# Another order of the stages of a hybrid block, with the warm-up products spread between the last pair's stages

### What does this kernel compute?

```python
def reference(x, ...):                       # x is (8, 512, 128), float32
    x = x + ssm(layernorm(x))                # 8 heads, head dim 64, state 128
    x = x + ffn(layernorm(x))                # ternary 128 x 128 weight
    x = x + attention(layernorm(x))          # over the 8 batches, 16 heads of 8
    return x + ffn(layernorm(x))

def ssm(x):
    u, sel = x @ in_proj_w.T, x @ sel_proj_w.T          # sel holds B, C, dt, lambda, theta
    dt, lam = softplus(sel_dt + dt_bias), sigmoid(sel_lam)
    B, C = rotate(B, cumsum(dt * theta)), rotate(C, cumsum(dt * theta))
    h[t] = alpha[t] * h[t-1] + beta[t] * u[t-1] B[t-1] + lam[t] * dt[t] * u[t] B[t]   # in order of t
    y[t] = h[t] C[t]
    return rmsnorm(y) @ out_proj_w.T
```

### Which lines change?

The list of stages is put in another order; no stage is added or dropped, and every engine's code for a stage is as before. The list below is cut: its first lines (pairs 0 and 1) and its last (the last pair and the attention) are shown, minus the order before, plus the order after. Among the moved stages are: `turn 0 1` (from ahead of `fill 7` to behind `fill 11`), `sum 0 1 0` (from between `u 1 1` and `u 1 2` to behind `z 1 3`), `rope 0 0` (from behind `weigh 0 3` to ahead of `weigh 0 1`), `project 3` (now behind four `warm`), `qkv_turn 3` (now behind `warm 7`), `late_query 0` (from ahead of `norm 0` to behind `weigh_values 0`) and `weigh_values 3` (now behind `residual 0`). Between `qkv_turn 3` and `qkv 3` the TensorE list has four `warm` where it had five.

```diff
 STAGES = """
-fill 0; fill 1; fill 2; fill 3; fill 4; stats 0 0; stats 0 1; fill 5; turn 0 0; fill 6; turn 0 1; fill 7; fill 8; center_us; fill 9; fill 10;
-fill 11; u 0 0; u 0 1; center_bc 0; u 0 2; u 0 3; stats 1 0; stats 1 1; u 0 4; center_bc 1; u 0 5; u 0 6; u 0 7; dt_a 0; center_bc 2; dt_b 0; dt_c 0;
-beta 0; z 0 0; alpha 0; stats 2 0; center_bc 3; z 0 1; z 0 2; stats 2 1; sums 0; angles 0; turn 1 0; z 0 3; weights 0; cosines 0; weigh 0 1;
-turn 1 1; weigh 0 2; u 1 0; u 1 1; band 0; sum 0 1 0; u 1 2; u 1 3; sum 0 2 0; u 1 4; u 1 5; weigh 0 3; sum 0 1 1; rope 0 0; u 1 6; u 1 7; sum 0 3 0;
-z 1 0; dt_a 1; dt_b 1; dt_c 1; z 1 1; beta 1; z 1 2; z 1 3; turn 2 0; alpha 1; turn 2 1; weigh 0 4; sum 0 2 1; sum 0 3 1; u 2 0; u 2 1; turn_own 0 0;
...
-qkv 0; sum 3 6 1; turn_own 3 1; ffn_turn 1; band 3; ffn_in 1; sum 3 6 0; scores 3; weigh 3 7; ffn 1; states 2; sum 3 7 0; sum 3 7 1; qkv_turn 1;
-carried 2; qkv 1; early 0; sum_out 3 1; states 3; turn_y 2; values 3; carried 3; project 2; ffn_in 2; ffn_turn 2; turn_y 3; ffn 2; project 3; warm 0;
-ffn_turn 3; qkv_turn 2; ffn_in 3; ffn 3; qkv 2; qkv_turn 3; warm 1; warm 2; warm 3; warm 4; warm 5; qkv 3; warm 6; early 1; early 2; warm 7; warm 8;
-warm 9; warm 10; warm 11; warm 12; warm 13; warm 14; warm 15; warm 16; warm 17; late_keys 0; soft 0; late_query 0; norm 0; weigh_values 0; warm 18;
-warm 19; warm 20; warm 21; warm 22; warm 23; warm 24; warm 25; warm 26; warm 27; warm 28; warm 29; warm 30; soft 1; weigh_values 1; norm 1;
-weigh_values 2; att_sum 0; weigh_values 3; att_sum 1; residual 0; att_sum 2; residual 1; last_turn 0; last_turn 1; last 0; residual 2; att_sum 3;
-warm 31; last 1; residual 3; last_turn 2; last 2; last_turn 3; last 3; warm 32; warm 33; warm 34; warm 35; warm 36; warm 37; warm 38; warm 39;
+fill 0; fill 1; stats 0 0; fill 2; stats 0 1; fill 3; fill 4; fill 5; turn 0 0; center_us; fill 6; fill 7; fill 8; fill 9; fill 10; fill 11;
+turn 0 1; u 0 0; u 0 1; u 0 2; u 0 3; center_bc 0; u 0 4; u 0 5; u 0 6; center_bc 1; u 0 7; dt_a 0; dt_b 0; center_bc 2; z 0 0; dt_c 0; alpha 0;
+beta 0; z 0 1; stats 1 0; stats 1 1; center_bc 3; sums 0; stats 2 0; stats 2 1; z 0 2; z 0 3; turn 1 0; angles 0; turn 1 1; u 1 0; u 1 1; weights 0;
+rope 0 0; cosines 0; weigh 0 1; u 1 2; u 1 3; u 1 4; u 1 5; u 1 6; u 1 7; weigh 0 2; dt_a 1; dt_b 1; weigh 0 3; turn 2 0; turn 2 1; dt_c 1; z 1 0;
+z 1 1; z 1 2; z 1 3; sum 0 1 0; sum 0 1 1; sum 0 2 0; sum 0 2 1; weigh 0 4; weigh 0 5; beta 1; band 0; turn_own 0 0; alpha 1; sum 0 3 0; rope 0 1;
+u 2 0; u 2 1; u 2 2; sum 0 3 1; sum 0 4 0; sum_out 0 0; weigh 0 6; weigh 0 7; sums 1; angles 1; stats 3 0; sum 0 5 0; u 2 3; u 2 4; turn_own 0 1;
...
+qkv 0; sum 3 5 0; band 3; sum 3 6 1; turn_own 3 1; ffn_turn 1; sum 3 6 0; scores 3; sum_out 3 0; ffn_in 1; weigh 3 7; ffn 1; states 2; sum 3 7 0;
+sum 3 7 1; qkv_turn 1; sum_out 3 1; carried 2; qkv 1; early 0; states 3; turn_y 2; values 3; carried 3; project 2; ffn_in 2; ffn_turn 2; turn_y 3;
+ffn 2; warm 0; warm 1; warm 2; warm 3; project 3; ffn_turn 3; qkv_turn 2; ffn_in 3; ffn 3; warm 4; warm 5; warm 6; qkv 2; warm 7; qkv_turn 3; warm 8;
+warm 9; warm 10; warm 11; early 1; early 2; late_keys 0; soft 0; norm 0; weigh_values 0; qkv 3; late_query 0; soft 1; warm 12; warm 13; warm 14;
+warm 15; warm 16; weigh_values 1; weigh_values 2; norm 1; warm 17; warm 18; warm 19; warm 20; warm 21; warm 22; warm 23; warm 24; warm 25; warm 26;
+warm 27; warm 28; warm 29; warm 30; warm 31; warm 32; warm 33; warm 34; warm 35; warm 36; att_sum 0; warm 37; warm 38; warm 39; residual 0;
+att_sum 1; att_sum 2; weigh_values 3; last_turn 0; residual 1; last 0; residual 2; last_turn 1; att_sum 3; last 1; last_turn 2; residual 3;
+last_turn 3; last 2; last 3;
 """
```

More of the change, by code:

```diff
@@ L60 @@
-z 1 0; dt_a 1; dt_b 1; dt_c 1; z 1 1; beta 1; z 1 2; z 1 3; turn 2 0; alpha 1; turn 2 1; weigh 0 4; sum 0 2 1; sum 0 3 1; u 2 0; u 2 1; turn_own 0 0;
-u 2 2; sum_out 0 0; sum 0 4 0; rope 0 1; weigh 0 5; sums 1; weigh 0 6; weigh 0 7; turn_own 0 1; sum 0 5 0; angles 1; sum 0 6 0; sum 0 7 0; weights 1;
-cosines 1; rope 1 0; u 2 3; scores 0; weigh 1 1; sum 0 5 1; sum 0 6 1; weigh 1 2; ffn_sum 0; weigh 1 3; z 2 0; z 2 1; u 2 4; sum 0 7 1; u 2 5; u 2 6;
-values 0; u 2 7; dt_a 2; dt_b 2; dt_c 2; sum 1 1 0; turn 3 0; z 2 2; z 2 3; alpha 2; turn 3 1; weigh 1 4; weigh 1 5; sum_out 0 1; sum 1 1 1;
@@ L64 @@
[L64 to L71, removed]
@@ new lines @@
+u 2 0; u 2 1; u 2 2; sum 0 3 1; sum 0 4 0; sum_out 0 0; weigh 0 6; weigh 0 7; sums 1; angles 1; stats 3 0; sum 0 5 0; u 2 3; u 2 4; turn_own 0 1;
+z 2 0; z 2 1; sum 0 6 0; sum 0 7 0; scores 0; weights 1; rope 1 0; cosines 1; u 2 5; u 2 6; values 0; sum 0 5 1; u 2 7; dt_a 2; sum 0 6 1; sum 0 7 1;
+z 2 2; z 2 3; weigh 1 1; weigh 1 2; weigh 1 3; ffn_sum 0; turn 3 0; turn 3 1; sum 1 1 0; sum 1 1 1; sum 1 2 0; u 3 0; rope 1 1; weigh 1 4;
+turn_own 1 0; dt_b 2; sum_out 0 1; dt_c 2; beta 2; sum 1 3 0; sum 1 2 1; band 1; sum 1 3 1; u 3 1; turn_own 1 1; alpha 2; u 3 2; sum 1 4 0;
@@ new lines @@
+weigh 1 5; sum_out 1 0; sums 2; scores 1; u 3 3; stats 3 1; states 0; angles 2; sum 1 5 0; cosines 2; weigh 1 6; carried 0; weigh 1 7; rope 2 0;
+z 3 0; z 3 1; u 3 4; weights 2; values 1; u 3 5; u 3 6; turn_y 0; u 3 7; dt_a 3; dt_b 3; alpha 3; sum 1 6 0; sum 1 5 1; sum 1 6 1; weigh 2 1;
+weigh 2 2; sum 1 7 0; sum 1 7 1; dt_c 3; beta 3; weigh 2 3; sum_out 1 1; z 3 2; z 3 3; sum 2 1 0; sum 2 1 1; project 0; weigh 2 4; sum 2 2 0;
+sum 2 2 1; turn_own 2 0; ffn_weights 0; sum 2 3 0; sum 2 3 1; sum 2 4 0; rope 2 1; turn_own 2 1; band 2; weigh 2 5; sums 3; scores 2; angles 3;
@@ new lines @@
+ffn_in 0; states 1; sum 2 5 0; weigh 2 6; weigh 2 7; ffn_center 0; cosines 3; weights 3; carried 1; weigh 3 1; weigh 3 2; sum_out 2 0; weigh 3 3;
+sum 2 5 1; sum 2 6 0; sum 2 6 1; sum 2 7 0; sum 2 7 1; rope 3 0; weigh 3 4; sum 3 1 0; sum 3 1 1; ffn_turn 0; sum 3 2 0; values 2; turn_y 1;
+sum 3 3 0; ffn 0; sum_out 2 1; sum 3 2 1; sum 3 3 1; weigh 3 5; project 1; weigh 3 6; sum 3 4 0; sum 3 5 1; qkv_turn 0; turn_own 3 0; rope 3 1;
+qkv 0; sum 3 5 0; band 3; sum 3 6 1; turn_own 3 1; ffn_turn 1; sum 3 6 0; scores 3; sum_out 3 0; ffn_in 1; weigh 3 7; ffn 1; states 2; sum 3 7 0;
```

### Where does the old version spend its time?

How to read it: one execution, slowest core, us unless ns; L and a number is a source line. 1 busy time by engine, 2 the same in 40 slices (tenths; PEclk the granted TensorE clock), 3 DMA queues, 4 the chain that set the end, 5 groups by cost and what they waited for, 6 DMA issues and landing times. The chain is left out here.

```text
span 198.6 us, 3674 instructions; the slowest of 8 cores (193.9 to 198.6 us)
## 1 busy us (share of the span) xinstructions
PE 187.9 (95%) x1322; PEld 142.0 (71%) x1322; DVE 157.8 (79%) x377; ACT 92.6 (47%) x199; POOL 38.1 (19%) x72
## 2 busy tenths in 40 slices
PE   7999787999999999999999999999999978899995
PEld 6677476777677867598676458564698966799884
DVE  0616789978999989988999979899985454759982
ACT  2259558647686676357545366323423521111120
POOL 1312261000000000004020008544041155000063
PEclk9999995899999999999999999999999985559999
DMA  5968922000011000002000002000000000000001
GB/s 119 273 179 209 235 39 53 2 0 3 7 29 25 5 0 0 4 7 54 3 0 4 5 6 53 0 3 0 0 3 0 3 2 0 0 5 0 0 13 45
DMA packets 9731, 6.89 MB, mean 35 GB/s; under 512 B 6224, under 2 KB 8688, under 8 KB 9584
## 3 DMA queue, kind: packets, MB, share of 16 engines
q1 hardware_dynamic: 9424, 6.17, 12.8%
q10 hardware_dynamic: 288, 0.47, 0.9%
HBM read 6.25 MB, written 0.28 MB: 33 GB/s over the span
## 5 line engine op out<-in xcount | busy, mean ns | idle before, releaser
L1143 PE MATMUL ps<-wu,x_all 128*128 128x512 f32 x96 | 46.8, 605 | 0.0
L352 DVE TENSOR_TENSOR wu<-u_buf,packed 128x1024 f32<-128x1024 f32 x28 | 33.9, 1234 | 0.7 <-PE ps L1143 0.7
L1029 PE MATMUL ps<-w_hi,xT_hi 128*128 128x268 f32 (+1 forms) x80 | 31.9, 399 | 1.2 <-DVE xT_lo L729 1.1
L511 ACT ACTIVATE u_buf<-ps 128x536 f32<-128x536 f32 (+1 forms) x33 | 20.0, 614 | 16.7 <-PE ps L1031 14.8
L1031 PE MATMUL ps<-w_hi,xT_lo 128*128 128x268 f32 (+1 forms) x80 | 25.4, 318 | 0.0
L1030 PE MATMUL ps<-w_lo,xT_hi 128*128 128x268 f32 (+1 forms) x80 | 25.3, 316 | 0.0
L1143 PEld LDWEIGHTS ps<-wu,x_all 128*128 128x128 f32 x96 | 16.6, 193 | 11.8 <-issue 11.1
L511 ACT ACTIVATE z_raw<-ps 128x512 f32<-128x512 f32 (+2 forms) x34 | 14.7, 459 | 19.4 <-PE ps L1236 12.5
L1029 PEld LDWEIGHTS ps<-w_hi,xT_hi 128*128 128x128 f32 x80 | 15.7, 197 | 7.1 <-issue 5.9
L1030 PEld LDWEIGHTS ps<-w_lo,xT_hi 128*128 128x128 f32 x80 | 15.7, 196 | 3.6 <-issue 3.1
L459 POOL TENSOR_SCALAR rstd<-mv 128x4 f32<-128x4 f32 x8 | 1.6, 202 | 79.1 <-DVE mv L722 78.8
(11 more groups left out here) (191 smaller groups left out, 361.7 us busy)
## 6 DMA issues: line engine op xcount, KB each, us to landing
x_all<-x SPq DMA_DIRECT2D x4, 256.0 KB, 6.0
w_raw<-bc_w SPq DMA_DIRECT2D x1, 1024.0 KB, 8.9
alpha_rows<-bounce SPq DMA_DIRECT2D x8, 128.0 KB, 3.2
mask<-mask_in SPq DMA_DIRECT2D x1, 768.0 KB, 10.3
x_all<-x SPq DMA_DIRECT2D x3, 192.0 KB, 5.8
w_raw<-us_w ACTq DMA_DIRECT2D x1, 268.0 KB, 5.7
x_all<-x SPq DMA_DIRECT2D x4, 64.0 KB, 3.8
w_out<-out_w SPq DMA_DIRECT2D x1, 256.0 KB, 5.3
```

Source lines behind the costliest of these rows:

```text
L352: return eng.tensor_tensor(wu[:, k % 3].rearrange("p (a c h e) -> p a c h e", a=2, c=2, e=PD), u, by, ALU.mult)
L511: return act.activation(dst, src, ACT.Copy)
L1029: pe.matmul(dst, hi, w_hi[:, w], start=True, stop=False)
L1143: last = pe.matmul(bank(4 - 2 * c + part), x_all[:, tile_of(q, i), :], wu[:, slot, 512 * part:512 * part + 512], start=i == 1, stop=i == PRE)
```

### What were the times without the change?

| | |
|---|---|
| time, median of 3 | 198.73 us |
| the profiled execution | 200.42 us, with a span of 198.6 us on its slowest core (core 5) |
| spans of the cores | 193.9, 196.6, 194.3, 197.4, 195.6, 198.6, 194.7, 194.7 us |
| their mean granted TensorE clock | 0.974, 0.939, 0.982, 0.957, 0.956, 0.940, 0.956, 0.991 |
| TensorE busy | 187.9 us, 95% |
| VectorE busy | 157.8 us, 79% |
| ScalarE, GpSimd busy | 92.6 us, 38.1 us |

### Faster or slower?

Run time went down by 0.84%.

The kernel takes 197.44 us (median of 20 runs, 196.01 us the fastest), beside 198.91 us before (20 runs). The ratio is 0.9916, with a 95% interval of 0.9894 to 0.9939: 0.8% faster.

The account below looks back on a forecast made before the run. TensorE without gaps and a nearly full VectorE bound the middle, a chain of short last-pair stages the end. 198.7 - 1.2 - 0.4 - 0.4 + 0.8 = 197.5 us, within 194.6 to 200.8 us.

Parts of the forecast that it names:

- the gain at the end: Last pair and attention, behind qkv_turn 1: clock 1.2 us, one warm-up product fewer 0.4 us, attention's order 0.4 us saved.
- the cost of the first part: Up to qkv_turn 1: sum 0 1 0 comes later, VectorE stands still longer at 40 to 50 us; 0.8 us charged.
- I credit 1.2 us: Around project 3 and qkv 2: warm-up products fill gaps; clock staying up would save about 2.3 us, 1.2 us credited.
- One warm-up product fewer ahead of qkv 3: Ahead of qkv 3: one warm-up product fewer saves 0.4 us, from 2.13 us over five.
- The attention's order: Attention: weigh_values 0 no longer behind late_query, att_sum 0 overlaps VectorE, the softmax's exponential is waited for; net 0.4 us saved.
- The strongest way to the other side: Lull grows about 4 us, half taken back, clock still falls at the end: 200.7 us; slower by over 0.2% given 0.31.
- the lull: VectorE's slack of 2.43 us at 40 to 50 us, said to grow as sum 0 1 0 comes later.

### Why was the prediction right, and where it missed?

The prediction was 197.5 us with a range of 194.6 to 200.8 us, and the measured median is 197.44 us. Its sum had four terms, and of them only the total came out: it had both the gain at the end and the cost of the first part too small, and that the two errors cancelled to within 0.1 us is luck. At the end (the list behind qkv_turn 1) it credited 2.0 us; the new last part with the old first part took 196.94 us beside 199.78 us before, ratio 0.9868 (0.9805 to 0.9930), some 2.6 us. For the first part (the list up to qkv_turn 1) it charged 0.8 us, and 1.4 us was measured.

The main cause of the measured outcome is TensorE's granted clock at the end. Before the change it fell to its lower level (1.2 GHz of 2.4) as project 3 began on five of eight cores, and on the slowest one it stayed there for some 17 us. With nothing but the warm-up products moved (four ahead of project 3, three ahead of qkv 2, one ahead of qkv_turn 3 and four behind it, in the place of one behind project 3 and five behind qkv_turn 3) the kernel took 196.94 us beside 199.30 us (ratio 0.9922, 0.9880 to 0.9964), and with them alone put back into the changed kernel the gain was gone (1.0021, 0.9979 to 1.0064). Four of them ahead of project 3, with four behind qkv_turn 3 and none around qkv 2, were enough for 0.9935 (0.9882 to 0.9988). One and the same program shows it too: of 35 executions of the kernel before, 33 had at least one core with a mean granted clock under 0.96, with a median of 199.31 us, and the two that had none took 196.69 and 196.76 us. The moved products are not all that bears on it, though. The list with the new first part and the old last part had a mean under 0.96 in 19 of 96 core records (one core of one execution each), beside 131 of 280 before: the order of the first part also changes how often and when the clock falls at the end, and why stays open.

Point by point:

- "I credit 1.2 us" for the clock: half of the 2.3 us that five warm-up products and the bias products behind qkv_turn 3 would save at full clock, since TensorE's gap ahead of the moved products stays. This is the step that missed. The gap did stay (TensorE 1.12 us busy of 2 in 160 to 162 us, 1.19 before), and the clock held all the same, on all eight cores, through project 3 and qkv 2; on four of them it fell behind that, for about 3.4 us. And the stake was mis-sized: those pieces are not all that runs at half clock. Between qkv_turn 1 and last_turn 3 a core with the clock down took 44.42 us and a core with it up 40.36 us, so 4.1 us and not 2.3 us; on the slowest core the change took back 3.94 us (44.42 to 40.48).
- One warm-up product fewer ahead of qkv 3, 0.4 us. That price was taken from the lower clock. With the clock up, the way from qkv_turn 3's transpose to the bias products went from 1.37 to 1.15 us, 0.22 us.
- The attention's order, 0.4 us. With the clock up it gives nothing at the end of the span. With four products ahead of project 3, four behind qkv_turn 3 and the old attention, the three cores that kept their clock took 21.8 us from qkv_turn 3 to last_turn 3 and 3.6 us from there to the end; the four that kept it after the change took 21.6 us and 3.9 to 4.9 us. What worth it has would lie in the clock too: it cuts TensorE's idle time ahead of the attention's first sum from 2.47 to 0.63 us. With the warm-up products alone moved, the clock fell there on seven of eight cores, and the first two sums took 5.25 us and not 3.84 us. With the new attention and the old first part it fell there on none. In the kernel's time this is not shown: the ratios of those two kernels, 0.9922 and 0.9868, have intervals that overlap.
- The first part, a charge of 0.8 us, because VectorE would stand still at 40 to 50 us while sum 0 1 0 waits. A cost is there, and larger: with the new first part alone the kernel took 200.17 us, ratio 1.0072 (1.0033 to 1.0110), which is 1.4 us. The reason given was wrong. VectorE is busier in that stretch (9.02 us, 7.57 before), and over the whole span it waits for a buffer of weighted tiles for 0.4 us, where it waited 0.7 us before. Its idle time stands at 30 to 31.5 us instead, 1.45 us in which it waits for a copy of ScalarE's. TensorE's weight loads wait for weighted tiles for 2.0 us in total, 0.5 us before; of its matmuls none does. New is also that TensorE waits for ScalarE between the u stages that follow one another, for 0.6 us. The waits of core 5 before the change and of core 4 after it (which instruction waited for which engine and tile, us in total, times, longest), before first:

```profile
DVE wu L352 <- PE ps L1143: 0.7, 1, 0.7
```

```profile
DVE wu L353 <- PE ps L1144: 0.4, 1, 0.4
PE ps L1030 <- ACT u_buf L512: 0.6, 2, 0.4
```

  The clock is low at 28 to 31 us. It fell in this part before the change, too: its mean was 0.68 from 30 to 40 us on core 5. Three stretches of core 4 after the change (busy us and instructions of each engine, then granted clock, share of DMA, GB/s):

```profile
26.00:28.00 2.00, 2.00 (x17) 1.86 (x17) 1.97 (x12) 0.47 (x2) 1.75 (x4) 0.95 0.04 12
28.00:30.00 2.00, 2.00 (x7) 1.51 (x6) 1.93 (x15) 0.73 (x3) 1.92 (x4) 0.50 0.01 2
30.00:32.00 2.00, 1.46 (x8) 1.16 (x6) 0.55 (x2) 1.64 (x4) 1.75 (x4) 0.69 0.31 70
```

  Among cores whose clock stayed up all the way to qkv_turn 3, the new first part costs 0.7 us or so: ten such cores with it reached qkv_turn 3 at 165.8 to 167.6 us (median 166.2), ten with the old one at 165.0 to 167.4 us (median 165.5). The rest of the 1.4 us would be a longer early fall of the clock. With the list of after up to u 1 7 its mean from 20 to 40 us was 0.74 on 7 of 32 profiled cores, and with the list of before it was under 0.83 on none of 32. Of those seven, the six in kernels with the whole new first part reached qkv_turn 3 at 169.8 to 170.0 us. Which stage of the first part does it was not settled. The new order up to u 1 7 alone, with all other stages as before, gave 0.9982 (0.9940 to 1.0024), but TensorE waited 1.1 us for weighted tiles in it, and the clock held at the end on seven of eight profiled cores.
- The strongest way to the other side, 200.7 us: the lull growing and the clock still falling. The time that it gives is near that of the kernel with the new first part and the old last part, 200.17 us, though the lull at 40 to 50 us had no share in it.

The Trainium skill, "TensorE: Matmul & The Clock Gate", section "Part 1: The HAM clock gate", says that the gate sets the clock to one of these two levels, by how busy the engine has recently been. The traces agree on the levels: every stretch of 2 us that lies inside a fall has 0.50. The same section says that the number of slow products at the start of one kernel differs from run to run, by the phase of the clock gate at its start. The traces show such a spread for falls in mid-kernel, and not its reason: with one and the same program, two of eight cores before the change had the clock up all through the end (21.97 and 21.98 us from qkv_turn 3 to last_turn 3), and five had it down from project 3 on (24.79 to 24.81 us).

### What carries over to other kernels?

When single cores of one program differ by several us at one place, compare the granted clock there before anything else: what a fall costs is measured between two marks on cores with it and without it, and it was 4.1 us here where the chain's own pieces suggested 2.3. Products that wait for nothing can be put ahead of a stage that waits, in the gap itself: four ahead of project 3 did what one behind it did not, and cost nothing that can be seen (18.38 us from qkv_turn 1 to qkv_turn 3, and 18.39 us before on a core with the clock up). Whether their place or their number does it was not tried. A change made of several parts can hide a loss in a gain: here the new first part alone made the kernel 0.7% slower than before, and the whole change 0.8% faster.

### What did the runs show of the hardware?

- No idle stretch ahead of the fall was long. On core 5 before the change TensorE's longest wait there was 0.85 us, and it was busy for 1.80, 1.19 and 1.58 us of 2 in the three stretches up to 164 us. The clock fell in the last of them.
- The same work does not always bring a fall. Cores 0 and 1 before the change started project 3 at 161.09 and 161.10 us and had been busy alike up to then (1.14 us of 2 at 158 to 160 us on both). On core 1 the clock fell as project 3 began, on core 0 only at 168 to 170 us. The stretch from 160 to 162 us, core 0 first:

```profile
160.00:162.00 2.00, 1.44 (x11) 1.21 (x11) 0.83 (x3) 1.04 (x3) 1.53 (x5) 1.00 0.02 4
160.00:162.00 2.00, 1.43 (x8) 1.20 (x8) 0.83 (x3) 1.04 (x3) 1.53 (x5) 0.83 0.01 4
```

- Nor does a longer gap. TensorE stood idle for 2.42 to 2.47 us ahead of the attention's first sum on 24 of the 64 profiled cores of all the kernels here: on 12 of them the clock fell there, on 12 it did not. What decides was not settled.
- A fall can last, even with TensorE busy without a break: on core 5 before the change it was 2.00 us busy of 2 in each stretch from 170 to 180 us, and the clock came back only just before 180 us. After the change the fall on core 4 was over within 6 us (0.79, 0.50 and 0.85 in its three stretches of 2 us).
